# A decoder layer in float32: the W products on 64 rows a head, and the step tables of opening and closing

### Which function is being tuned?

```python
s = hs @ Ws1.T @ Ws2.T + bs2
s = jnp.clip(s, -CLAMP, CLAMP).reshape(B, T, H, M).transpose(0, 2, 1, 3)
z = jax.lax.cumlogsumexp(s, axis=2)
es = jnp.exp(s)
enz = jnp.exp(-z)
A = jnp.einsum('bhtd,bhjd->bhtj', q, k) * scale
A = jnp.where(mask, A, 0.0)
ok = enz * jnp.einsum('bhtj,bhjm->bhtm', A, es)
qv = jax.nn.softmax(ok, axis=-1)
W2 = jnp.einsum('bhtm,bhjm->bhtj', qv * enz, es)
W2 = jnp.where(mask, W2, 0.0)
o = jnp.einsum('bhtj,bhjd->bhtd', W2, v)
...
o_n = o * jax.lax.rsqrt(jnp.mean(o * o, axis=-1, keepdims=True) + EPS) * g_norm_weight
o_g = o_n * (g * jax.nn.sigmoid(g))
return o_g.reshape(B, T, H * DV) @ Wo.T
```

### Which lines change?

The two products of a sequence (head 0 and head 1) each take their own 64 rows of es_t and of qet; head 0 writes the W bank, head 1 the bank in which O of the same step will write. es_t has one copy, all of its rows used, written by one exponential of 128 partitions for each half of the tokens, and the zero fill is gone. The W step now has the wait for og_done that the O step had. VectorE masks the two heads' products in two operations of 256 columns. The tables of steps are new: the pair loop's, and in the cross attention one table for the opening (with what was the first turn) and one for the closing (the last three turns), where each entry names its sequence. The tiles hid_hi and hid_lo get addresses of their own. Cut to its core, with the matmul engine's tables of the pair loop in full and the first rows of the others:

```diff
@@ -69,8 +69,8 @@
-FILLS = [("QK", 0), ("SN", 0), ("QK", 1), ("ST", 0), ("SN", 1), ("QK", 2), ("QK", 3), ("VG", 0), ("QK", 4),
-    ("VG", 1), ("QK", 5), ("VG", 2), ("QK", 6), ("VG", 3), ("ST", 1), ("VG", 4), ("VG", 5), ("QK", 7), ("VG", 6),
+FILLS = [("QK", 0), ("SN", 0), ("ST", 0), ("QK", 1), ("SN", 1), ("QK", 2), ("QK", 3), ("VG", 0), ("QK", 4),
+    ("QK", 5), ("VG", 1), ("VG", 2), ("QK", 6), ("VG", 3), ("ST", 1), ("VG", 4), ("VG", 5), ("QK", 7), ("VG", 6),
     ("VG", 7), ("CS", 0), ("CS", 1)]
 NFILL = len(FILLS)
 NDRAIN = NFILL - 2
@@ -111,27 +111,27 @@
...
-PE_ORDER = [("A", 0), ("QK", 0), ("E", 0), ("A", 1), ("SN", 0), ("E", 1), ("A", 2), ("T", 0), ("QK", 1), ("A", 3),
-    ("ST", 0), ("W", 0), ("E", 2), ("SN", 1), ("T", 1), ("QK", 2), ("QK", 3), ("O", 0), ("W", 1), ("VG", 0),
-    ("T", 2), ("E", 3), ("W", 2), ("O", 1), ("QK", 4), ("VG", 1), ("O", 2), ("T", 3), ("QK", 5), ("OT", 0),
-    ("VG", 2), ("W", 3), ("QK", 6), ("VG", 3), ("OT", 1), ("Y", 0), ("O", 3), ("ST", 1), ("VG", 4), ("VG", 5),
-    ("OT", 2), ("QK", 7), ("Y", 1), ("VG", 6), ("Y", 2), ("OT", 3), ("VG", 7), ("CS", 0), ("Y", 3), ("CS", 1)]
...
+PE_ORDER = [("A", 0), ("QK", 0), ("A", 1), ("E", 0), ("SN", 0), ("ST", 0), ("A", 2), ("E", 1), ("QK", 1), ("E", 2),
+    ("T", 0), ("A", 3), ("W", 0), ("SN", 1), ("QK", 2), ("T", 1), ("QK", 3), ("O", 0), ("E", 3), ("VG", 0),
+    ("W", 1), ("QK", 4), ("T", 2), ("O", 1), ("W", 2), ("T", 3), ("QK", 5), ("OT", 0), ("O", 2), ("VG", 1),
+    ("VG", 2), ("QK", 6), ("W", 3), ("Y", 0), ("VG", 3), ("O", 3), ("OT", 1), ("ST", 1), ("VG", 4), ("VG", 5),
+    ("Y", 1), ("OT", 2), ("QK", 7), ("VG", 6), ("OT", 3), ("Y", 2), ("VG", 7), ("CS", 0), ("Y", 3), ("CS", 1)]
...
@@ -332,10 +332,10 @@
     places["rest"] = nc.sbuf_base
     v, gate = sb("v", [P, SEQS, 2 * DK]), sb("gate", [P, SEQS, 2 * DK])
     u_full = gate[:, 0:4, :].rearrange("p b c -> p (b c)")
-    es, es_t = sb("es", [P, SEQS, 2 * SLOTS]), sb("es_t", [P, 2, ALL])
+    es, es_t = sb("es", [P, SEQS, 2 * SLOTS]), sb("es_t", [P, ALL])
     enz = sb("enz", [P, SEQS, 2 * SLOTS])
     att, okb, ex = sb("att", [P, 2, 4, TOK]), sb("okb", [P, 2, 4, SLOTS]), sb("ex", [P, 2, 4, SLOTS])
-    qe, qet, w2t = sb("qe", [P, 2, 4, SLOTS]), sb("qet", [P, 2, 2, TOK]), sb("w2t", [P, 2, 4, TOK])
+    qe, qet, w2t = sb("qe", [P, 2, 4, SLOTS]), sb("qet", [P, 2, 2, TOK]), sb("w2t", [P, 2, 2, 2, TOK])
     ogt_hi, ogt_lo = sb("ogt_hi", [P, 2, 4, TOK], F32R), sb("ogt_lo", [P, 2, 4, TOK], F32R)
     og, junk = sb("og", [P, 2, 4, DK]), sb("junk", [P, 4, DK])
     wo_raw, wo = sb("wo_raw", [P, 2, DIM]), sb("wo", [P, 2, DIM])
@@ -356,7 +356,7 @@
     u_ready, u_full_done, us_done = sem("u_ready"), sem("u_full_done"), sem("us_done")
     es_hi_done, es_lo_done, tri_done = sem("es_hi_done"), sem("es_lo_done"), sem("tri_done")
     wo_hi_done, wo_lo_done, ogt_lo_done = sem("wo_hi_done"), sem("wo_lo_done"), sem("ogt_lo_done")
-    wo_scaled, zeros_set, half_set, pair_done = sem("wo_scaled"), sem("zeros_set"), sem("half_set"), sem("pair_done")
+    wo_scaled, half_set, pair_done = sem("wo_scaled"), sem("half_set"), sem("pair_done")
     fill, drain, summed = sem("fill"), sem("drain"), sem("summed")
     rope_parts, roped, v_done, th_done = sem("rope_parts"), sem("roped"), sem("v_done"), sem("th_done")
     es_t_done, es_done, enz_done = sem("es_t_done"), sem("es_done"), sem("enz_done")
@@ -473,18 +473,19 @@
                     pe.wait_ge(qet_done, at(i, g))
                     pe.wait_ge(w2_done, at(i, g - 1))
+                    pe.wait_ge(og_done, at(i, g - 2))
                     for u in range(4):
                         b, h = 2 * g + u // 2, u % 2
-                        mm = pe.matmul(ps_w[:, u * TOK:(u + 1) * TOK], es_t[:, h, b * TOK:(b + 1) * TOK],
-                                       qet[:, g % 2, u // 2, :], start=True, stop=True)
+                        rows = slice(h * SLOTS, (h + 1) * SLOTS)
+                        mm = pe.matmul((ps_w, ps_o[g % 2])[h][:, u // 2 * TOK:(u // 2 + 1) * TOK], es_t[rows, b * TOK:(b + 1) * TOK],
+                                       qet[rows, g % 2, u // 2, :], start=True, stop=True)
                     mm.then_inc(w_ready, 1)
                 elif step == "O":
                     pe.wait_ge(w2_done, at(i, g))
                     pe.wait_ge(v_done, 8 * i + 2 * g + 2)
-                    pe.wait_ge(og_done, at(i, g - 2))
                     for u in range(4):
                         b, h = 2 * g + u // 2, u % 2
-                        mm = pe.matmul(ps_o[g % 2][:, u * DK:(u + 1) * DK], w2t[:, g % 2, u, :],
+                        mm = pe.matmul(ps_o[g % 2][:, u * DK:(u + 1) * DK], w2t[:, g % 2, u // 2, h, :],
                                        v[:, b, h * DK:(h + 1) * DK], start=True, stop=True)
                     mm.then_inc(o_ready, 1)
                 elif step == "OT":
@@ -597,8 +598,10 @@
                 elif step == "W":
                     dve.wait_ge(w_ready, at(i, g))
                     dve.wait_ge(o_ready, at(i, g - 2))
-                    dve.tensor_tensor(w2t[:, s, :, :], bank(ps_w, 0, 512, 4),
-                                      tri.unsqueeze(1).to_broadcast([P, 4, TOK]), ALU.mult).then_inc(w2_done, 1)
+                    for h in range(2):
+                        ins = dve.tensor_tensor(w2t[:, s, :, h, :], bank((ps_w, ps_o[s])[h], 0, 256, 2),
+                                                tri.unsqueeze(1).to_broadcast([P, 2, TOK]), ALU.mult)
+                    ins.then_inc(w2_done, 1)
                 elif step == "O":
                     dve.wait_ge(rms_done, at(i, g))
                     dve.wait_ge(drain, drained(i, ("VG", 2 * g + 1)))
@@ -733,10 +736,7 @@
                     if attend:
                         act.wait_ge(w_ready, at(i, 2 * n + 1))
                     cols = slice(n * HALF, (n + 1) * HALF)
-                    if not attend:
-                        act.wait_ge(zeros_set, 1)
-                    act.activation(es_t[0:64, 0, cols], st[0:64, n, :], ACT.Exp)
-                    act.activation(es_t[64:128, 1, cols], st[64:128, n, :], ACT.Exp).then_inc(es_t_done, 1)
+                    act.activation(es_t[:, cols], st[:, n, :], ACT.Exp).then_inc(es_t_done, 1)
                 elif step == "SN":
                     act.wait_ge(drain, drained(r, ("SN", n)))
                     if attend:
@@ -772,8 +772,6 @@
         pool.wait_ge(qk_hi_done, 1)
         pool.tensor_tensor(qk_lo[:, :, :], qk_raw[:, :, :], qk_hi[:, :, :].bitcast(F32), ALU.subtract).then_inc(qk_lo_done, 1)
         pool.memset(minus_half[:, :], -0.5).then_inc(half_set, 1)
-
-        pool.memset(es_t[:, :, :], 0.0).then_inc(zeros_set, 1)
         pool.wait_ge(vg_hi_done, 1)
         pool.tensor_tensor(vg_lo[:, :, :], vg_raw[:, :, :], vg_hi[:, :, :].bitcast(F32), ALU.subtract).then_inc(vg_lo_done, 1)
@@ -874,64 +872,75 @@
...
-X_PE_START = [("7A", 0, 7), ("7E", 0, 7), ("7A", 1, 7), ("G", 0, 0), ("7E", 1, 7), ("7A", 2, 7), ("7T", 0, 7),
-    ("7E", 2, 7), ("7W", 0, 7), ("7A", 3, 7), ("7T", 1, 7), ("7O", 0, 7), ("7E", 3, 7), ("7T", 2, 7), ("7W", 1, 7),
...
-X_PE_FIRST = [("Y", 0), ("G", 0), ("L2", 0), ("L1", 0), ("AV", 0), ("L2", 1), ("L1", 1), ("AB", 0), ("AV", 1),
-    ("G", 1), ("T", 0), ("U", 1), ("T", 1), ("AB", 1), ("Y", 1), ("G", 2), ("AT", 0), ("TT", 0), ("T", 2), ("U", 2),
...
-X_PE_LAST = [("G", 0), ("L2", 0), ("G", 1), ("U", 1), ("AV", 0), ("L2", 1), ("G", 2), ("U", 2), ("T", 0), ("L1", 0),
-    ("U", 3), ("AV", 1), ("T", 1), ("AB", 0), ("L1", 1), ("AB", 1), ("U", 4), ("Y", 0), ("T", 2), ("AT", 0), ("T", 3),
...
+X_PE_START = [("7A", 0, 7), ("7A", 1, 7), ("7E", 0, 7), ("7A", 2, 7), ("7E", 1, 7), ("7A", 3, 7), ("7E", 2, 7),
+    ("7T", 0, 7), ("7W", 0, 7), ("7E", 3, 7), ("7T", 1, 7), ("7O", 0, 7), ("7W", 1, 7), ("G", 0, 0), ("7T", 2, 7),
...
+X_PE_END = [("L2", 0, 6), ("U", 1, 5), ("T", 0, 5), ("U", 2, 5), ("L2", 1, 6), ("AV", 0, 6), ("L1", 0, 7),
+    ("U", 3, 5), ("T", 1, 5), ("AV", 1, 6), ("AB", 0, 6), ("L1", 1, 7), ("AB", 1, 6), ("U", 4, 5), ("Y", 0, 5),
...
@@ -954,14 +963,14 @@
...
@@ -970,17 +979,13 @@
 def steps_of(tables, turn):
-    table = tables[("_START", "_FIRST", "", "_LAST").index(PHASES[turn])]
-    if turn < 0:
+    phase = PHASES[turn]
+    table = tables[("_START", "", "_END").index(phase)]
+    if phase:
         yield from table
         return
     for step, n in table:
-        b = turn + AHEAD.get(step, 2)
-        if step in ("WH", "WL"):
-            if turn == 0:
-                yield step, n, n
-        elif 0 <= b < SEQS:
-            yield step, n, b
+        yield step, n, turn + AHEAD.get(step, 2)
 def parts_of(step, n):
@@ -1065,7 +1070,7 @@
     gate_hi, gate_lo = w13_hi[:, :, W13_ALL - EXPERTS:], w13_lo[:, :, W13_ALL - EXPERTS:]
     avt, att = sb("avt", [P, 2, 4, TOK]), sb("att", [P, DIM])
     th, gated, hid = sb("th", [P, 2, 2, HID]), sb("gated", [P, 2, 2, HID]), sb("hid", [P, 2, 2, HID])
```

(55 more changed lines are left out.)

### Where does the old version spend its time?

The page is one execution under the profiler, slowest core; times in us unless marked ns, Lnnn a source line. Parts: engine busy times, 40 slices in busy tenths (PEclk is TensorE's granted clock), DMA queues, the critical chain, the costliest instruction groups (busy, mean ns, idle before and its releaser), DMA issues. The chain is left out here.

```text
span 630.2 us, 14212 instructions
## 1 busy us (share of the span) xinstructions
PE 589.2 (93%) x4426; PEld 502.9 (80%) x4426; DVE 484.5 (77%) x1118; ACT 380.1 (60%) x1181; POOL 283.8 (45%) x325
## 2 busy tenths in 40 slices
PE   6797999999999999999999999886779999999997
PEld 5666888988988888888888888775558778877776
DVE  6974986986986986987887887668567877876765
ACT  4065557567567567567666575756675676667363
POOL 3462563763754664665565474455741111211000
PEclk9898999999999999999999999998799999999999
DMA  8100200200100110010020000600000000000000
GB/s 267 66 0 1 86 1 1 83 0 0 64 19 0 40 44 0 20 63 0 0 83 0 18 2 0 236 34 2 1 3 3 10 11 10 3 11 10 4 10 18
DMA packets 10316, 19.29 MB, mean 31 GB/s; under 512 B 2336, under 2 KB 5920, under 8 KB 10144
## 3 DMA queue, kind: packets, MB, share of 16 engines
q1 hardware_dynamic: 10272, 18.74, 8.7%
HBM read 17.55 MB, written 1.05 MB: 30 GB/s over the span
## 5 line engine op out<-in xcount | busy, mean ns | idle before, releaser
L799 POOL TENSOR_TENSOR sa_qe<-sa_ex,sa_enz 128x256 f32<-128x256 f32 x32 | 23.4, 730 | 84.9 <-ACT sa_ex L700 84.9
L726 ACT ACTIVATE sa_v<-bank 128x256 f32<-128x256 f32 x64 | 24.5, 383 | 60.2 <-PE bank L173 60.0
L171 PE MATMUL bank<-ht_hi,sa_qk_hi 128*128 128x512 f32 x128 | 55.6, 435 | 0.0
L171 PE MATMUL bank<-sa_vg_hi,ht_hi 128*128 128x512 f32 x128 | 52.8, 413 | 1.3 <-DVE sa_rope_sin L642 0.6
L793 POOL TENSOR_TENSOR sa_qt<-sa_rope_cos,sa_rope_sin 128x512 f32<-128x512 f32 x32 | 41.2, 1288 | 26.9 <-DVE sa_rope_sin L642 25.7
L700 ACT ACTIVATE sa_ex<-sa_okb,sa_minus_top 128x64 f32<-128x64 f32 x128 | 42.9, 339 | 15.1 <-DVE sa_minus_top L596 15.1
L640 DVE TENSOR_TENSOR sa_rope_cos<-bank,con 128x512 f32<-128x512 f32 x64 | 43.9, 685 | 9.7 <-PE bank L173 9.5
L173 PE MATMUL bank<-ht_hi,sa_qk_lo 128*128 128x512 f32 x128 | 51.0, 399 | 0.0
L172 PE MATMUL bank<-ht_lo,sa_qk_hi 128*128 128x512 f32 x128 | 50.7, 396 | 0.0
L173 PE MATMUL bank<-sa_vg_hi,ht_lo 128*128 128x512 f32 x128 | 50.6, 395 | 0.0
L172 PE MATMUL bank<-sa_vg_lo,ht_hi 128*128 128x512 f32 x128 | 50.5, 394 | 0.0
(11 more groups left out here) (210 smaller groups left out, 1875.5 us busy)
## 6 DMA issues: line engine op xcount, KB each, us to landing
sa_qk_raw<-in_wqk SPq DMA_DIRECT2D x8, 512.0 KB, 5.0
sa_vg_raw<-in_wvg SPq DMA_DIRECT2D x8, 512.0 KB, 3.3
sa_wo_raw<-in_wo SPq DMA_DIRECT2D x8, 256.0 KB, 3.6
xf_w_raw<-in_w SPq DMA_DIRECT2D x2, 640.0 KB, 10.2
xf_w_raw<-in_w SPq DMA_DIRECT2D x1, 1152.0 KB, 8.6
xs<-in_x SPq DMA_DIRECT2D x2, 512.0 KB, 4.6
hn<-in_w SPq DMA_DIRECT2D x2, 512.0 KB, 4.4
out<-xs SPq DMA_DIRECT2D x8, 128.0 KB, 1.7
```

Of the source, the lines that this page charges most:

```text
L171: pe.matmul(out, w_hi, m_hi, start=first, stop=False)
```

### How fast was the old version?

| | |
|---|---|
| time, median of 3 runs (lowest to highest) | 633.55 us (632.15 to 635.58) |
| the profiled execution: its time, its span | 632.11 us, 630.2 us |
| TensorE (PE) busy | 589.2 us, 93% of the span |
| TensorE weight loads (PEld) busy | 502.9 us, 80% |
| VectorE (DVE) busy | 484.5 us, 77% |
| ScalarE (ACT) busy | 380.1 us, 60% |
| GpSimd (POOL) busy | 283.8 us, 45% |
| granted TensorE clock, mean | 0.981 of full |

### What did the forecast say?

The prediction took TensorE to set the pace between about 60 and 400 us. From 633.5 us it took 13 for the W products, added 3 for masks and wait, took 4 for tables: 619.5; forecast 619 us, range 611 to 627.

### Did it help?

The kernel needs nearly the same time, 0.42% less.

The changed kernel takes 629.63 us (median of 20 runs, 626.81 to 631.86) beside 632.96 us for the kernel before on the same chips: 3.3 us less. The ratio, estimated over all runs and not from the two medians, is 0.9958, 95% interval 0.9943 to 0.9972. The forecast was 14 us less.

What follows compares the result with a forecast made beforehand.

Steps and rivals of the forecast that it cites:

- TensorE bounds the pair loop: Between about 60 and 400 us TensorE is busy 59.73 of 60 us, so work removed there shortens the time nearly one for one.
- Two heads on separate rows overlap, about 1.8 times cheaper: W products: two heads on 64 rows each, writing different banks, overlap in the array; TensorE cost falls from 34.2 to 19 us.
- Hence 15 us saved, 13 of them on the path: W products: 15 us of TensorE work saved, of which the 28 of 32 steps before the last pair carry 13.
- ScalarE loses a half of its es_t exponentials and is not the limit: ScalarE: half of the es_t exponentials fall away; no time was counted for it in the sum.
- VectorE's second mask operation and the earlier wait cost 3 us: W step: masks of 2 x 418 ns for 685, and a wait for the O bank's reader one step sooner; together 3 us.
- New tables take back 4 us at the last pair and the end: Last pair, start of cross attention and end: tables without a seam between turns may take back some 4 us.
- The sum: Whole kernel: 633.5 - 13 + 3 - 4 = 619.5 us; faster by over 0.5% given 0.90, slower 0.04.

### Why was the prediction wrong?

The main cause: TensorE pays about 0.35 us each time it goes from full rows to 64 rows and back. The pair loop (one turn for each pair of heads) does so once in each of its four W steps, the groups of eight instructions that the change split, and this takes most of the 0.45 us that the halved rows would save there. With one more full-row product in each W step, set between the 64-row products instead of ahead of them, that is with one more round trip in each of the 32 steps and no more work, the kernel went from 634.60 to 644.69 us.

- *TensorE bounds the pair loop.* Right. It is busy 59.68 of 60 us after too, and with the W products issued twice the kernel took 15.8 us longer, where the starts of the added products account for 14.
- *Two heads on separate rows overlap, about 1.8 times cheaper.* Right for what it costs to add one, and even low: 0.055 us for an instruction where a full-row one starts every 0.112. Eight of them would so save 0.45 us a step, 14 us in 32 steps.
- *Hence 15 us saved, 13 of them on the path.* This step failed. It took the price per instruction from groups of the cross attention that stay in one form of the array for longer (32 instructions of the value products start in a row, 16 of the score products) and applied it to groups of 8 between full-row work, with nothing for the change of form. With 128 rows put back and all else as changed, the kernel took 634.19 us, so that the 64 rows are worth 4.6 us by the medians (5.8 by the ratios to the kernel before), in place of 13. In the array itself it is less. At the W step that saves most, its start to the next start fell from 0.89 to 0.65 us, and its neighbours grew from 0.90 to 0.99 and from 0.14 to 0.19: a net 0.10 us. Over the four W steps of a turn it is 0.26 us, 0.06 a step, some 2 us in 32. The rule for this is in the Trainium skill, page "TensorEngine Tiling (Array Packing)", section Tiling Modes: changing the mode, not just the tile, drains TensorE. The trace agrees in that both changes of form come with a delay and that a round trip costs 0.35 us; whether the array empties in between it doesn't show.
- *ScalarE loses a half of its es_t exponentials and is not the limit.* Put at nothing, but with the new tables it is worth 0.27 us in each of six turns: with both exponentials VectorE comes late to the addition that frees a bank, and the output projection (Y) at the end of the turn waits for it. That is as much as the array's 0.26 us, out of the 0.74 us by which a turn grew when the 128 rows were put back.
- *VectorE's second mask operation and the earlier wait cost 3 us.* With the new tables they cost nothing that the times show: full rows with the second bank and two masks took 634.19 us, full rows with one bank and one mask 635.95, with intervals that overlap. A mask is 2 x 419 ns, as was read. But the wait was priced without regard to the order. With the tables as before, the W change made the kernel 675.89 us: TensorE waited 26.3 us in all for og, the gated output that VectorE makes from the bank that W now needs, and the granted clock from 120 to 180 us was 0.94 of full.
- *New tables take back 4 us at the last pair and the end.* Wrong in sign. The tables alone took 635.95 us, 3.4 more than before. The end of the kernel won 0.5 us and the loop lost 0.2 a turn, where the third score step now waits for VectorE's mask (0.22 us shown as idle, 0.4 us more between the starts) and, with both exponentials, the last Y step for its bank. The opening is 3 us longer; by the traces, one wait there for VectorE (for the clamp of the slot scores that the ST step makes, which the new order has earlier) lasts 2.0 us for 0.6, and the granted clock of the first 50 us is 0.93 for 0.97.
- *The sum.* Forecast -13 + 3 - 4 = -14. Measured, along the chain of kernels: +3.4 for the tables, -1.8 for bank and masks (within noise), -4.6 for the 64 rows with the single exponential: -3.0. That is the difference of the chain's ends by construction and no second proof; the kernel before measured 632.96, 632.60 and 632.16 us in the three sets of runs, so that each term is good to about 1 us.

What stays open: which of the delays of under 0.1 us at other steps make up the remaining 0.2 us of a turn; and how the 2 us that the changed kernel wins behind the pair loop divide. The tables alone won 0.5 there, no run took the last pair by itself, and the clock has a part in it: from 420 to 430 us it was 1.00 in the changed kernel and 0.83 both with the tables alone and with 128 rows put back.

### What carries over to other kernels?

Splitting the array by rows has a price for each group and a gain for each instruction: here 0.35 us for the round trip and 0.056 us saved per float32 instruction of 128 columns. From these two a group would break even at about 6 instructions, which is an estimate, as no run had other lengths than 4, 8 and 16. Groups had 8 here and saved little; by the same estimate a group of 16 would save some 0.5 us. Setting the group beside other work of the same form might save the round trip, but no run tried it. Where TensorE is full, read its starts and not its busy time, and look at the neighbours of what was changed, where such a price shows. A product that borrows another step's bank takes over that step's wait: its place in the order has to move with it, and both are one change. Work that falls away on an engine that is not the limit can still free a bank earlier.

### What was not expected of the hardware?

- Entering 64 rows delays the first instruction, and coming back delays the next full-row one, though both sides are ready; with four instructions on each side of a full-row product the starts are 0.42, 0.26 and 0.42 us apart, where the same product on full rows is followed after 0.21 us by the entry into 64 rows.
- In turns with two waits of at most 2.1 us and an otherwise full TensorE the granted clock fell to 1.2 GHz for 3.4 us each time (window clock 0.94, starts 0.43 us apart for 0.23).
